# A two-layer-norm, attention and router kernel on eight cores: the head in parts of two tiles, the up weights in two loads, and four smaller rewrites

## The chip, the cores and the metric

The kernel runs as one program on all 8 cores of one Trainium2 chip (two dies of four cores). Nothing is exchanged between cores. The time of a run is the device time in microseconds (us) of the slowest core. Engines are named as the profile names them: PE (matrix products; PEld is its weight load), DVE (vector), ACT (scalar, activation functions), POOL (general purpose) and SP (here only a DMA queue). A q behind a name is the engine's own queue.

## The reference, cut to what matters

The input is `x` of 8 x 1024 tokens of 256 numbers, everything in float32.

```python
xn = layernorm(x)
# attention: a decaying sum over the tokens, one decay per head (16 heads)
S_t = lam * S_{t-1} + k v_t ;  o_t = q . S_t          # v = xn
o   = o * rsqrt(mean(o*o) + eps) * norm_weight ;  attn = o @ o_w.T
# mixture of experts: softmax scores of 8 experts in 4 groups, keep the best 2 groups, take the best 2 experts
scores = softmax(xn @ w_gate.T) ; s = scores + expert_bias
weights, topk_idx = top 2 of s within the 2 best groups
routed_in = xf[flat_idx] * weights                     # the flat indices are expert numbers 0..7
h = silu(grouped(routed_in, w1)) * grouped(routed_in, w3) ; routed_out = grouped(h, w2)
shared = (silu(xf @ sw1.T) * (xf @ sw3.T)) @ sw2.T
out = x + attn + shared.at[topk_idx].add(routed_out)
```

The routed part reads and writes only the first 8 rows of the flattened tokens, since `topk_idx` holds expert numbers. Each core computes the 1024 tokens of one batch in full, and one of those 8 rows. For that row it needs the router's choice of all 8192 tokens.

## The kernel before

**Work of a core.** "Own" tokens are the core's 1024 tokens, in 8 tiles of 128 (two halves `i` of 512, four parts of two tiles). They are normalized, transposed (`xnt`), scanned (`e_sb`), and go through two up products and one down product (`wup`, `wdn`) and the output product (`wo`). The tokens of the other seven batches arrive transposed in 7 pieces of 1 MB (`xt`). They are only multiplied with the gate weights (`route_x`), and their squares with a column of ones (`route_squares`), so that the router's logits can be put right for mean and deviation afterwards on DVE. The router runs in two batches: batch 0 are the first 4096 tokens (own tokens and pieces 1 to 3), batch 1 the others.

**Order.** Each engine runs one list, written out by hand; semaphores tie the lists together. SP issues loads in the order own part 0, own part 1, `wup`, own parts 2 and 3, the pieces, `wdn`, `wo`. ACT issues small loads first (`par`, `ident`, `row`, `cst`).

**Head.** For each part DVE takes the statistics (`layer_norm`, L486 to L492), POOL makes the reciprocal deviation by a power (`token_scale`, L302, L305), ACT normalizes with L383, DVE with L727. PE transposes part by part (L859), ACT copies a half of 512 tokens out of PSUM (`copy_x`, L347), and PE starts the up products (`up_part`, L868). An up part is an output block of 128 columns: `(i, m, n)` is token half, block, and gate or up side; each has two products (k = 0, 1), which the profile shows as two instructions each. When the gate weights stand ready, PE starts the router with the own tokens (`route_own`, L889). In front of this stands a wait for the seventh of the set-up steps of DVE (`C_SETUP`), which is the copy of `p_qk` (L756).

**Middle.** PE alternates router products (L880), up products (L868) and the transposes of the logits (`route_transposes`, L918). `route_mean_squares` (L896) ends batch 0's accumulation, and `copy_logits` (L367) takes it out. DVE then runs for each batch: `route_stats` (L575 to L598, with a Newton iteration of nine steps for the reciprocal deviation), `route_scale` (L604), then, after ACT's `router_exp` (L372), `route_scores` (L611 on), `route_groups`, `route_ranks` (L667 to L694, whose end is `picked`), `own_part`, `route_rows` and `row_parts`. `gate_mul` (L507) multiplies an up block with its gate.

**Second half.** After the row's own gate products (L1016) PE runs `o_part` and `d_part` (L925: out and down products, two tiles each), which ACT drains (`drain_o` L423, `drain_d` L428). Between them stand products for the one row, the count of `picked` (L1049), and the row's shared part (L1059), which waits for POOL's `row_en` (L330). Then DVE makes the routing weights (`weights`, L803 to L814) chunk by chunk, PE transposes them (`weight_transposes`, L1078), DVE copies them (`copy_weights`, L819), PE gathers (L1094), ACT applies silu (L469) and PE reduces (L1109).

The order of ACT and of the vector engine's last part before the change:

```python
            router_exp(1)                        # L416, ahead of drain_o(0)
            drain_o(0)                           # L432
            A.activation(silu_first[:, :], power[:, :], ACT.Silu)
            ...                                  # row_ht, row_rms
            drain_d(0)
            drain_o(1)
```

Of the kernel before, what the change touches and what calls it, by code (L numbers as in the profile page):

```python
# [4 lines left out]
P = 128  # L5
CORES = 8
DIM = 256
KC = DIM // P
SEQ = 1024
TOKENS = CORES * SEQ  # L10
TILE = 512
# [8 lines left out]
SLOT = 32  # L20
# [4 lines left out]
CLOCK_PRODUCTS = 14  # L25
# [9 lines left out]
OWN_PARTS = 4  # L35
OT = NT * TT // OWN_PARTS
ROW_BUFS = 4
RSQRT_GUESS = 1597463007.0

# [6 lines left out]
QK_SETUP, TOP_SETUP, C_SETUP = 1, 4, 7  # L46


def build(nc, x_t, x_own, x_row, small, w_up, w_down, w_o, w1, w2, w3, identity, consts, out_own, out_row):
# [13 lines left out]
    with ctx:  # L63
# [3 lines left out]
        def sem(name):  # L67
# [26 lines left out]
        wup = sb("wup", [P, KC, 512])  # L94
# [32 lines left out]
        silu_first = sb("silu_first", [P, 1])  # L127
# [66 lines left out]
        tp = [[bank[0], bank[1]], [bank[2], bank[3]]]  # L194
# [4 lines left out]
        p_qk, p_wg, p_row = bank[6][:, 0:KC], bank[5][:, 0:EO], bank[2][:, 0:KC * E]  # L199
# [11 lines left out]
        small_in, ident_in, cst_in, up_in, row_in = (  # L211
            sem(n) for n in ("small_in", "ident_in", "cst_in", "up_in", "row_in"))
# [16 lines left out]
        sq_ready = sem("sq_ready")  # L229
# [54 lines left out]
        def _(pool):  # L284
# [13 lines left out]
            def token_scale(i):  # L298
# [9 lines left out]
            token_scale(1)  # L308
            pool.wait_ge(row_step, 4)
# [3 lines left out]
            token_scale(2)  # L313
            token_scale(3)
# [5 lines left out]
            pool.wait_ge(a_step, 3)  # L320
            G.tensor_tensor(a_parts[:, :, 2, :], a_f[:, :].unsqueeze(1).to_broadcast([P, 4, E]),
                            a_h[:, :].bitcast(f32).unsqueeze(1).to_broadcast([P, 4, E]), ALU.subtract)\
                .then_inc(a_step, 1)

# [7 lines left out]
                .then_inc(row_en_ready, 1)  # L332

        @block.scalar
        def _(act):
            act.dma_start(par[:, :], small).then_inc(small_in, 16)
            act.dma_start(ident, identity).then_inc(ident_in, 16)
            act.dma_start(row[:, :], x_row).then_inc(row_in, 16)
            act.dma_start(cst[:, :], consts).then_inc(cst_in, 16)
# [4 lines left out]
            def copy_x(i):  # L344
                for k in range(KC):
                    act.wait_ge(tp_ready, 2 * i + k + 1)
                    A.activation(xnt[:, i, k, :], tp[i][k], ACT.Copy).then_inc(xnt_ready, 1)  # L347
# [21 lines left out]
            def router_exp(b):  # L369
                act.wait_ge(scaled, b + 1)  # L370
                at = slice(CT * BATCHES[b][0], CT * BATCHES[b][1])
                A.activation(prob[:, at, :], prob[:, at, :], ACT.Exp).then_inc(exp_ready, 1)  # L372
# [3 lines left out]
            act.wait_ge(power_set, 1)  # L376
            A.activation(silu_first[:, :], power[:, :], ACT.Silu)
# [8 lines left out]
            normalize(0, [0])  # L386
            normalize(1, [0])
            copy_x(0)
# [3 lines left out]
            normalize(2, range(OT))  # L392
            normalize(3, [0])
            copy_x(1)
            squares(1)
            squares(2)
            silu(0, 0)
            squares(3)
# [17 lines left out]
            router_exp(1)  # L416
# [16 lines left out]
            A.activation(silu_first[:, :], power[:, :], ACT.Silu)  # L433
# [3 lines left out]
            drain_d(0)  # L437
            drain_o(1)
# [33 lines left out]
        def _(dve):  # L472
# [21 lines left out]
            def scan(i):  # L494
# [3 lines left out]
                for k in range(KC):  # L498
                    dve.wait_ge(xnt_ready, 2 * i + k + 1)
# [45 lines left out]

            route_at = [0] * NB
# [21 lines left out]
            def route_stats(b):  # L568
# [14 lines left out]
                mark(b, V.tensor_scalar(nx, x, -0.5, None, ALU.mult))  # L583
# [6 lines left out]
                for _ in range(3):  # L590
                    mark(b, V.tensor_tensor(t, y, y, ALU.mult))
                    after(b)
                    mark(b, V.tensor_tensor(t, t, nx, ALU.mult))
                    after(b)
                    mark(b, V.scalar_tensor_tensor(y, t, 1.5, y, ALU.add, ALU.mult))
                    after(b)
                if b == 0:
                    mark(b, V.memset(tok_rstd[:, 0:OWN_TILES], 1.0))  # L598
                    after(b)
# [624 lines left out]
```

## Time and profile before

| | |
|---|---|
| time, median of 3 runs (lowest, highest) | 78.39 us (78.39, 78.71) |
| time of the profiled execution | 78.31 us |
| span of its slowest core, core 3 | 76.5 us |
| spans of the other cores | 75.4 to 76.3 us |
| granted PE clock | 0.998 to 1.000 on every core |
| busy on core 3 | PE 71.2 us, DVE 59.2 us, ACT 47.6 us, POOL 9.7 us |

The span runs from the first to the last instruction of a core; 1.8 us of the time lie outside it. Times in the profile are in us from the start of the span of core 3. A matmul's end is modelled and matmuls overlap in the pipeline, so a busy PE says only that it is supplied, not that it is at its peak.

### The profile page before, as it was taken

How to read it: one execution, taken by the hardware profiler on the slowest of the kernel's cores; microseconds unless marked ns; L12 is line 12 of the kernel's file. 1: busy time of each engine (PE TensorE's matmuls, PEld its weight loads, DVE VectorE, ACT ScalarE, POOL GpSimd, SP SyncE). 2: the span in 40 equal slices, each digit the busy share in tenths (PEclk: the TensorE clock that was granted, in tenths of full speed). 3: DMA queues.
4: the chain of work that ended last, by engine and by line, in shares of the span. 5: the costliest groups of instructions: out<-in, count | busy, mean ns of one | idle time of the engine just before them, and what ended most of it. 6: DMA issues, size and time to landing. Idle time of an engine off the chain costs nothing.

```text
span 76.5 us, 1901 instructions; the slowest of 8 cores (75.4 to 76.5 us)
## 1 busy us (share of the span) xinstructions
PE 71.2 (93%) x744; PEld 46.1 (60%) x744; DVE 59.2 (77%) x197; ACT 47.6 (62%) x69; POOL 9.7 (13%) x30
## 2 busy tenths in 40 slices
PE   3999896999999999999999999999799999999970
PEld 3999742636553453534453887358486777767750
DVE  2076767899999588699999999999989998982210
ACT  0296655399992959949493759835546644769200
POOL 6017227400000003500000200000700000000000
PEclk9999999999999999999999999999999999999999
DMA  1899999999999899830999894000000024032100
GB/s 13 248 195 276 319 305 276 306 353 351 381 304 347 308 317 349 291 116 11 302 246 296 233 385 173 17 0 0 0 9 4 0 102 172 0 137 107 39 9 1
DMA packets 4681, 13.96 MB, mean 182 GB/s; under 512 B 568, under 2 KB 832, under 8 KB 4544
## 3 DMA queue, kind: packets, MB, share of 16 engines
q1 hardware_dynamic: 4216, 13.63, 55.9%
q10 hardware_dynamic: 456, 0.21, 1.3%
q8 instruction: 6, 0.10, 0.6%
q14 instruction: 3, 0.02, 0.1%
HBM read 12.79 MB, written 1.05 MB: 181 GB/s over the span
## 4 chain that ended last, share of the span: by engine, by line
PE 75%; DMA 10%; POOL 3%; ACT 3%; DVE 2%; SPq 2%; issue 1%; POOLq 0%; DVEq 0%
PE pair L925 18%; PE pair L880 17%; PE pair L868 16%; DMA own<-x_own 10%; PE pair L1109 6%; PE pair L1094 4%; PE pair L1078 3%; PE pair L1036 2%; PE pair L1059 2%; PE pair L948 2%; ACT xn L383 1%; PE pair L859 1%; PE pair L889 1%; PE pair L918 1%; SPq L261 1%
## 5 line engine op out<-in xcount | busy, mean ns | idle before, releaser
L868 PE MATMUL pair<-xnt,wup 128*128 128x512 f32 x32 | 15.9, 611 | 0.0
L469 ACT ACTIVATE xt<-pair 128x1024 f32<-128x1024 f32 (+1 forms) x9 | 8.1, 929 | 3.9 <-PE pair L1094 3.9
L948 PE MATMUL pair<-ones 128*128 128x128 f32 x48 | 8.5, 335 | 1.3 <-DVE ones_b L722 1.3
L948 PEld LDWEIGHTS pair<-ones 128*128 128x128 f32 x48 | 7.6, 243 | 1.5 <-DVE ones_b L722 1.3
L355 ACT ACTIVATE sq_b<-xt 128x2048 f32<-128x2048 f32 x4 | 7.6, 1908 | 1.1 <-DMA xt<-x_t 1.0
L925 PE MATMUL pair<-wdn,xn 128*128 128x256 f32 x32 | 8.1, 392 | 0.0
L925 PE MATMUL pair<-wo,e_sb 128*128 128x256 f32 x32 | 8.0, 389 | 0.0
L868 PEld LDWEIGHTS pair<-xnt,wup 128*128 128x128 f32 x32 | 5.3, 190 | 4.6 <-issue 4.3
L880 PE MATMUL pair<-xt,wgx 128*32 128x256 f32 x112 | 7.4, 382 | 0.0
L925 PEld LDWEIGHTS pair<-wdn,xn 128*128 128x128 f32 x32 | 5.7, 189 | 1.7 <-issue 0.8
L925 PEld LDWEIGHTS pair<-wo,e_sb 128*128 128x128 f32 x32 | 5.7, 190 | 1.1 <-ACT xt L423 0.2
L355 ACT ACTIVATE sq<-xt 128x2048 f32<-128x2048 f32 x3 | 5.7, 1909 | 0.8 <-DMA xt<-x_t 0.8
L486 DVE BATCH_NORM_STATS2 stats<-own 128x6 f32<-128x256 f32 x8 | 3.0, 418 | 3.7 <-DMA own<-x_own 3.7
L880 PEld LDWEIGHTS pair<-xt,wgx 128*32 128x32 f32 x112 | 3.3, 109 | 3.4 <-issue 1.5
L1109 PE MATMUL pair<-xt,ws 128*32 128x128 f32 x128 | 4.9, 278 | 0.0
L383 ACT ACTIVATE xn<-own,shift,rstd 128x256 f32<-128x256 f32 x5 | 2.9, 597 | 2.9 <-POOL shift L305 2.9
L880 PE MATMUL pair<-sq_b,wsq 128*32 128x256 f32 x64 | 4.2, 380 | 0.0
L1094 PE MATMUL pair<-a_blk,ws_tr_sb 64*128 64x256 f32 x32 | 3.7, 322 | 0.0
L1109 PEld LDWEIGHTS pair<-xt,ws 128*32 128x32 f32 x128 | 3.1, 109 | 1.1 <-issue 0.3
L859 PE MATMUL pair<-ident,xn 128*128 128x128 f32 x16 | 2.5, 281 | 1.2 <-ACT xn L383 1.2
L317 POOL TENSOR_TENSOR rms<-rms,power 128x8 f32<-128x8 f32 x1 | 1.6, 1633 | 15.7 <-DVE rms L543 15.7
L428 ACT ACTIVATE xt<-pair 128x512 f32<-128x512 f32 x3 | 1.8, 598 | 2.9 <-PE pair L925 2.9
(182 smaller groups left out, 127.6 us busy)
## 6 DMA issues: line engine op xcount, KB each, us to landing
xt<-x_t SPq DMA_DIRECT2D x7, 1024.0 KB, 17.7
xt<-w SPq DMA_DIRECT2D x4, 512.0 KB, 8.2
own<-x_own SPq DMA_DIRECT2D x4, 256.0 KB, 5.8
sq<-w SPq DMA_DIRECT2D x1, 1024.0 KB, 12.7
out_own<-own SPq DMA_DIRECT2D x4, 256.0 KB
wup<-w_up SPq DMA_DIRECT2D x1, 512.0 KB, 7.6
wdn<-w_down SPq DMA_DIRECT2D x1, 256.0 KB, 21.4
wo<-w_o SPq DMA_DIRECT2D x1, 256.0 KB, 18.8
```

The lines of the kernel that those rows point to most:

```text
L355: A.activation(sq_of[a][:, :, h * HALF:h * HALF + HALF], xt[:, :, HALF * j:HALF * j + HALF], ACT.Square).then_inc(sq_ready, 1)
L383: A.activation(xn[:, n, :], own[:, n, :], ACT.Identity, bias=shift[:, n:n + 1], scale=rstd[:, n:n + 1]).then_inc(xn_ready[i], 1)
L469: A.activation(s_rows[:, n % ROW_BUFS, part], z[n % 2][:, part], ACT.Silu).then_inc(row_act_ready, 1)
L486: V.bn_stats(stats[:, t, :], own[:, t, :]).then_inc(stat_step, 1)
L859: last = T.transpose(tp[i // 2][k][:, (at + t) * P:(at + t + 1) * P], xn[:, OT * i + t, k * P:(k + 1) * P], ident)
L868: last = T.matmul(up[i][2 * m + n], wup[:, k, cols], xnt[:, i, k, :], start=(k == 0), stop=(k == KC - 1))
L880: last = T.matmul(to[:, halves, :], w[:, SLOT * slot:SLOT * slot + SLOT], groups[:, c, halves, :], start=(start and j == 0), stop=(stop an ...
L925: last = T.matmul(bank_of[:, t * DIM:(t + 1) * DIM], rows_of(t, k), w[:, k, :], start=(k == 0), stop=(k == KC - 1))
L948: T.matmul(bank[6][:, 0:P], ones[:, :], ones[:, :], start=True, stop=True)
L1078: last = T.transpose(p_wst[:, j * P:(j + 1) * P], ws[:, t:t + 4, :].rearrange("p t r -> p (t r)"), ident)
L1094: last = T.matmul(z[n % 2][:, u * TILE + j * DIM:u * TILE + (j + 1) * DIM], ws_t[q][rows_u, at * P:(at + 1) * P], a_blk[rows_u, :, :].rear ...
L1109: last = T.matmul(p_acc[SLOT * c:SLOT * c + SLOT, :], ws[:, 8 * n + j, :], s_rows[:, n % ROW_BUFS, at * HID:(at + 1) * HID], start=(n == 0 ...
```

## The change

- **Head.** `wup` is loaded in two halves (block m = 0 on SP's queue between own parts 1 and 2, block m = 1 on ACT's queue between `row` and `cst`). Transposes, copies and up products of the first half of the own tokens go in parts of two tiles: `up_part` takes a range of tokens. All four up parts of the first 256 tokens now stand ahead of the transposes of part 2, the later 256 tokens behind. `copy_x` copies both k of a part at once. The vector engine takes part 2's and part 3's statistics ahead of the row's, and its scan of the first half (`scan(0)`) ahead of the copy of `p_qk`. `p_qk` moves to the bank of the router's logits.
- **Squares.** For piece 4 the vector engine adds the squares of the two k (`sum_squares`), and PE multiplies one instead of two.
- **Deviations.** The Newton iteration has seven steps in place of nine, with a factor that the exponential takes back.
- **Ranks.** Three operations of `route_groups` and `route_ranks` write in the order of memory and read strided, where they wrote strided before.
- **Order.** `router_exp(1)` stands behind `drain_d(0)`, with its table loaded behind `drain_o(0)`; POOL makes `row_en` ahead of its part of `a_parts`; the vector engine makes `place` first and the other row values of batch 1 after the weights of chunks 0 and 1; additions of drained parts move behind weight copies; router and up products are interleaved anew.

```diff
@@ sync, scalar: loads
-                    sp.dma_start(wup[:, :, :], w_up.rearrange("p (k n) -> p k n", k=KC)).then_inc(up_in, 16)
+                    sp.dma_start(wup[:, 0, :, :, :], w_up[0].rearrange("p (k n h) -> p k n h", k=KC, n=2))\
+                        .then_inc(up_in[0], 16)
...
             act.dma_start(row[:, :], x_row).then_inc(row_in, 16)
+            act.dma_start(wup[:, 1, :, :, :], w_up[1].rearrange("p (k n h) -> p k n h", k=KC, n=2)).then_inc(up_in[1], 16)
             act.dma_start(cst[:, :], consts).then_inc(cst_in, 16)
@@ scalar
-            router_exp(1)
...
             drain_o(0)
-            A.activation(silu_first[:, :], power[:, :], ACT.Silu)
+            A.activation(exp_first[:, :], power[:, :], ACT.Exp)
...
             drain_d(0)
+            router_exp(1)
+            A.activation(silu_first[:, :], power[:, :], ACT.Silu)
             drain_o(1)
@@ vector
+            def sum_squares(j):
+
+                dve.wait_ge(sq_ready, j)
+                at = slice(HALF * (j % 2), HALF * (j % 2) + HALF)
+                s = sq_of[j // 2]
+                V.tensor_tensor(s[:, 0, at], s[:, 0, at], s[:, 1, at], ALU.add).then_inc(sq_added, 1)
...
-                mark(b, V.scalar_tensor_tensor(r[:, :, 0:4].rearrange("p t i -> p i t"), by_j[:, :, :, 0], -1.0,
-                                               by_j[:, :, :, 1], ALU.mult, ALU.subtract))
+                mark(b, V.scalar_tensor_tensor(r[:, :, 0:4], by_j[:, :, :, 0].rearrange("p i t -> p t i"), -1.0,
+                                               by_j[:, :, :, 1].rearrange("p i t -> p t i"), ALU.mult, ALU.subtract))
...
-                low = r_pairs[:, :, 0, :].rearrange("p x i -> p i x")
-                mark(b, V.tensor_tensor(low, low, pairs_j, ALU.subtract))
+                low = r_pairs[:, :, 0, :]
+                mark(b, V.tensor_tensor(low, low, pairs_j.rearrange("p i x -> p x i"), ALU.subtract))
...
+            scan(0)
             dve.wait_ge(qk_sum, 1)
             done(V.tensor_copy(c_col[:, :], p_qk))
...
-            scan(0)
             scan(1)
...
             read_mean_squares()
+            sum_squares(4)
+            route_scores(0)
             gate_mul(0, 1)
-            route_scores(0)
...
             weights(0)
             weights(1)
+            route_rows(1)
+            row_parts(1)
...
             copy_weights(1)
             weights(2)
-            add_o_parts(slice(4, 6))
+            add_d_parts(slice(0, 4))
             copy_weights(2)
             weights(3)
@@ tensor
+            up_part(0, 0, 0, tokens=early)
+            up_part(0, 0, 1, tokens=early)
             transposes(1)
+            pe.wait_ge(up_in[1], 16)
+            up_part(0, 1, 0, tokens=early)
+            pe.wait_ge(setup, TOP_SETUP)
+            up_part(0, 1, 1, tokens=early)
+            transposes(2)
+            pe.wait_ge(cst_in, 16)
+            T.matmul(p_qk, heads, qk[:, :], start=True, stop=True).then_inc(qk_sum, 1)
+            pe.wait_ge(xnt_ready, 2)
+            up_part(0, 0, 0, tokens=late)
             transposes(3)
+            up_part(0, 0, 1, tokens=late)
             pe.wait_ge(setup, C_SETUP)
...
             route_x(3)
+            up_part(0, 1, 0, tokens=late)
             route_squares(3)
             route_mean_squares()
-            up_part(0, 1, 1, [0])
+            up_part(0, 1, 1, [0], tokens=late)
             route_transposes(0)
-            up_part(0, 1, 1, [1])
+            up_part(0, 1, 1, [1], tokens=late)
             route_x(4, start=True)
-            route_squares(4)
             pe.wait_ge(silu_ready, 1)
             up_part(1, 0, 0)
             route_x(5)
-            route_squares(5)
-            route_x(6)
             pe.wait_ge(h_ready, 1)
             up_part(1, 0, 1)
-            route_squares(6)
+            route_squares(4)
+            route_x(6)
+            route_squares(5)
             route_x(7)
-            route_squares(7, stop=True)
             pe.wait_ge(silu_ready, 2)
             up_part(1, 1, 0, [0])
+            route_squares(6)
+            route_squares(7, stop=True)
+            up_part(1, 1, 0, [1])
             route_transposes(1)
-            up_part(1, 1, 0, [1])
             up_part(1, 1, 1)
```

## Rows read from the trace of the kernel before

**Rows 1.** The chain of waits that ended last, head: start us, us, what.

```profile
2.10 7.91 DMA own<-x_own
...
17.24 1.00 PE pair L889 x16
```

**Rows 2.** The same chain, middle of the span.

```profile
24.23 1.06 PE pair L868 x2
...
25.72 0.86 PE pair L868 x2
26.58 1.86 PE pair L880 x32
...
30.36 2.73 PE pair L880 x48
...
41.80 0.57 PE pair L1016 x16
42.37 1.92 PE pair L925 x8
```

**Rows 3.** The same chain, where batch 1 of the router meets PE.

```profile
55.43 0.65 PE pair L1059 x32
...
58.01 0.65 PE pair L1078 x4
```

**Rows 4.** Loads of the own parts, by tile: issue and landing.

```profile
L261 SPq DMA_DIRECT2D own<-x_own x4: 391/418/429, 0.7 to 2.6; - x4
...
DMA to landing us min/median/max: 3.4/5.8/8.5
```

**Rows 5.** The load of `cst`, by tile: issue and landing.

```profile
L339 ACTq DMA_DIRECT2D cst<-consts x1: 358/358/358, 2.4 to 2.4; - x1
...
DMA to landing us min/median/max: 8.0/8.0/8.0
```

**Rows 6.** DVE in the head, in order of time: start us, us.

```profile
7.97 0.16 DVE L737 TENSOR_SCALAR lam<-lam 128x2 f32<-128x2 f32 x1
...
8.37 0.42 DVE L740 BATCH_NORM_STATS2 row_stats<-row 8x6 f32<-8x256 f32 x1
...
11.45 0.75 DVE L486 BATCH_NORM_STATS2 stats<-own 128x6 f32<-128x256 f32 x2
...
13.64 0.77 DVE L727 TENSOR_SCALAR xn<-own,mean_var,rstd 128x256 f32<-128x256 f32 x1 [0.58 <-POOL rstd L302]
...
14.86 2.33 DVE L501 TENSOR_TENSOR_SCAN e_sb<-lam,xnt 128x512 f32<-128x512 f32 x2
```

**Rows 7.** DVE and ACT around the router's two batches, in order of time.

```profile
31.25 0.42 DVE L611 TENSOR_REDUCE total<-prob 128x32 f32<-128x256 f32 x1 [0.79 <-ACT prob L372]
...
45.23 0.44 ACT L372 ACTIVATE prob<-prob 128x288 f32<-128x288 f32 x1 [0.93 <-DVE prob L604]
...
46.31 0.41 DVE L611 TENSOR_REDUCE total<-prob 128x32 f32<-128x256 f32 x1
...
48.12 0.60 ACT L428 ACTIVATE xt<-pair 128x512 f32<-128x512 f32 x1
...
54.06 0.43 DVE L694 TENSOR_TENSOR picked<-rank,cst 128x256 bf16<-128x256 bf16 x1
```

**Rows 8.** Groups of instructions by form: busy us, mean ns of one.

```profile
L684 DVE SCALAR_TENSOR_TENSOR rank<-xt 128x128 bf16<-128x128 bf16 x2 | 1.5, 732 | 0.0
...
L539 DVE TENSOR_TENSOR xt<-xt 128x1024 f32<-128x1024 f32 x1 | 1.2, 1226 | 0.0
...
L595 DVE SCALAR_TENSOR_TENSOR tok_rstd<-newton_t,tok_rstd 128x32 f32<-128x32 f32 x6 | 1.2, 192 | 0.2
...
L689 DVE TENSOR_TENSOR rank<-rank,xt 128x128 bf16<-128x128 bf16 x2 | 0.9, 444 | 0.0
...
L680 DVE TENSOR_TENSOR xt<-xt 128x128 bf16<-128x128 bf16 x2 | 0.6, 289 | 0.0
...
L709 DVE SCALAR_TENSOR_TENSOR row_w<-own_rank,cst,prob 128x32 f32<-128x32 f32 x2 | 0.5, 268 | 0.0
```

More of the change, by code:

```diff
@@ L308, in _ @@
             token_scale(1)
+            token_scale(2)
+            token_scale(3)
             pool.wait_ge(row_step, 4)
@@ L344, in copy_x @@
             def copy_x(i):
-                for k in range(KC):
-                    act.wait_ge(tp_ready, 2 * i + k + 1)
-                    A.activation(xnt[:, i, k, :], tp[i][k], ACT.Copy).then_inc(xnt_ready, 1)
+                at = OT * P * (i % 2)
+                act.wait_ge(tp_ready, i + 1)
+                A.activation(xnt[:, i // 2, :, at:at + OT * P], tp[i], ACT.Copy).then_inc(xnt_ready, 1)
             def squares(j):
@@ L384, in normalize @@
                                  scale=rstd[:, n:n + 1]).then_inc(xn_ready[i], 1)
-            normalize(0, [0])
+            normalize(0, range(OT))
+            copy_x(0)
             normalize(1, [0])
-            copy_x(0)
+            act.wait_ge(power_set, 1)
+            A.activation(silu_early[:, :], power[:, :], ACT.Silu)
+            copy_x(1)
+            normalize(2, range(OT))
+            normalize(3, [0])
             act.wait_ge(row_step, 6)
@@ L391, in _ @@
                 .then_inc(row_norm, 1)
-            normalize(2, range(OT))
-            normalize(3, [0])
-            copy_x(1)
+            copy_x(2)
+            copy_x(3)
             squares(1)
             squares(2)
+            squares(3)
             silu(0, 0)
-            squares(3)
             silu(0, 1)
@@ L735, in _ @@
             normalize(1, [1])
-            dve.wait_ge(decay_exp, 1)
-            done(V.tensor_scalar(lam[:, :], lam[:, :], 1.0, None, ALU.add))
-            done(V.reciprocal(lam[:, :], lam[:, :]))
+            layer_norm(2)
+            dve.wait_ge(zeros_set, 4)
+            dve.wait_ge(gate_mean, 1)
+            done(V.tensor_copy(top[:, 0:EO], p_wg))
+            layer_norm(3)
             dve.wait_ge(row_in, 16)
@@ L910, in route_squares @@
                 a, h = j // 2, j % 2
-                pe.wait_ge(sq_ready, j)
-                route_products(a, [wsq[:, :]] * KC, [sq_of[a][:, k, :] for k in range(KC)], slice(h, h + 1),
+                halves = range(KC)
+                if j in SUMMED:
+                    pe.wait_ge(sq_added, SUMMED.index(j) + 1)
+                    halves = range(1)
+                else:
+                    pe.wait_ge(sq_ready, j)
+                route_products(a, [wsq[:, :] for _ in halves], [sq_of[a][:, k, :] for k in halves], slice(h, h + 1),
                                stop=stop).then_inc(sq_routed, 1)
@@ L1180 @@
     shared = {
-        "w_up": rows(np.concatenate([np.asarray(L0_ffn_sw1).T, np.asarray(L0_ffn_sw3).T], axis=1)),
+        "w_up": np.stack([rows(np.concatenate([np.asarray(w).T[:, m * HID:(m + 1) * HID]
+                                               for w in (L0_ffn_sw1, L0_ffn_sw3)], axis=1)) for m in range(2)]),
         "w_down": rows(np.asarray(L0_ffn_sw2).T),
```

126 lines of the change are left out of this document (59 added, 67 removed).

## The prediction

> **What bounds the kernel now.** I read the chain of waits first. It begins with the load of own part 2, which lands at 2.10 + 7.91 = 10.01, goes through that part's normalization to PE, and from there stays on PE almost to the end [rows 1 to 3]. The reader is to see in it one joint, the router's start on the own tokens at 17.24 (L889, "router start" below). All PE work behind it hangs on that time. The chain alone hides a second bound, so I read the vector engine in order of time next. It waits 0.79 for batch 0's exponential until 31.25, and from there to the end of `picked` at 54.06 + 0.43 = 54.49 no idle time is shown for it: 23.24 of work on end [rows 7]. PE meets it there: it counts `picked`, then stands until 55.43 for POOL's `row_en`, and reaches the weight transposes at 58.01 [rows 3]. So before 58 the kernel has two bounds of equal length, and a saving on one alone is worth nothing. About 0.5% (0.39 us) is what a measurement can tell from no change.
>
> **Head.** Part 3 was issued at 2.6 and landed 8.5 later, at 11.0 [rows 4]; `cst` landed at 2.4 + 8.0 = 10.4 [rows 5], between part 2 and part 3, though three small loads alone stood ahead of it in its queue. I read this as two queues taking turns, one load each. Then the second half of `wup` takes the turn that `cst` had, `cst` goes behind part 3, and part 2 passes half of `wup`. Part 3 gains what `cst` took behind part 2, 10.4 - 10.0 = about 0.3, an estimate from these rows: 10.7. It gains nothing if the queues mix differently (11.0), and up to 1.0 more if the half on ACT's queue falls behind it altogether (parts 2 and 3, 256 KB each as that half is, landed 1.0 apart, 10.0 and 11.0); I take 10.7.
>
> From part 3's arrival on, before, its normalization on DVE (L727) starts 13.64 - 11.45 = 2.19 later, because it waits for POOL; the row's statistics (8.37 on, 0.8) fit into that wait [rows 6]. Now follow 0.41 to 0.77 of normalization (0.41 taken: no memory fill of POOL runs beside it), two small steps on `lam` (8.37 - 7.97 = 0.40), as much again for the two on the gate weights, the scan of the first half 2.33, the copy of `p_qk` with its hand-over 0.2. Sum 5.9 [rows 6]. Behind that copy PE may start the router: 10.7 + 5.9 = 16.6, against 17.24: **-0.6**. PE itself is ready earlier. It fills the wait for part 2 with four half up parts (8 products of half a block, 3.4), copies and normalization end near 12.8, and transposes and two late halves bring it to 15.75. So it waits 0.85 for a vector engine that now scans first. The work left behind the router start is the same (six blocks of up products were done before, two whole and two half up parts now), so only the start moves.
>
> **PE from the router start to the row's gate products.** Before: 41.80 + 0.57 - 17.24 = 25.13 [rows 1, 2]. An up product behind router products costs 1.06, behind transposes 0.86: 0.20 for the return. Router blocks of 16: 32 take 1.86, 48 take 2.73, so one is 0.87 and the entry behind up products 0.12 [rows 2]. The summed squares drop half a block: -0.43. The new interleaving has six stays in the router behind up products in place of four: 2 x 0.20 + 2 x 0.12 = +0.64. The logits' copy is now covered by half a product only: +0.1. Together **+0.3**; bounds -0.3 (the returns cost nothing) and +0.4. The end of L1016 is at 16.6 + 25.4 = 42.1, before 42.37.
>
> **Deviations, squares and gate on the vector engine, batch 0.** Two chained steps less, with the little idle time between them, are 2 x (0.192 + 0.2 / 6) = 0.45 (L595) [rows 8]; the addition is 1.23 (L539) [rows 8] and lies in the 0.79 of idle and what the iteration gave; `gate_mul` goes behind the scores: +0.7. All this ends in front of batch 1's exponential, and whether it counts depends on what is late there.
>
> **Exponential of batch 1.** Before, it ran at 45.23 as soon as it was scaled, and the scores began at 46.31 [rows 7]. Now it stands behind `drain_d(0)`, so behind PE: from 42.1, `o_part(0)` 1.92, the row's five small products 0.54, `d_part(0)` as long as the other, 1.9, the drain 0.60, the exponential 0.44 and hand-overs: 5.4, so scores at **47.5** [rows 2, 7]. ACT's own way (drain, table load, two small copies) is as long. The vector engine is done with its work ahead of the scores at about 46.31 + 0.7 (the gate) - 0.5 (batch 0's ranks, below) - 0.45 = 46.1 and then waits 1.4. What the deviations and batch 0's ranks save disappears in this wait: **+1.2** on `picked`.
>
> **Ranks.** Batch 1 alone counts. L684 writes with a step of 16 bytes and takes 732 ns, L689 with 8 bytes 444; L680 reads strided, writes straight and takes 289 for as many elements [rows 8]. At that price the three gain 0.66. Against this speaks a strided read of 32 elements, L709, with 268. Its excess over a plain one of that length (L595) is 76 ns, part of it its pointer operand; put on 128 elements it is 0.3 at most over the operations of the three whose reads are strided. Half of that taken off leaves -0.5; bounds -0.66 and, if a strided read costs as L684's write does, +0.44. `picked` ends at 47.5 + (54.49 - 46.31) - 0.5 = 55.2, before 54.49.
> The Trainium skill ("Advanced Engine Details and Errata", SBUF Cachelines) says that memory is read in lines of 16 bytes and that a stream with a new line at each access is slower. The new reads step by 128 bytes, so by that rule the cost moves from the write to the read and the sum ends near 79.7; L709, with a step of 36 bytes, shows little of it.
>
> **From `picked` to the end.** POOL's `row_en` no longer stands behind `a_parts`, so PE does not wait until 55.43: the way from `picked` to the weight transposes shrinks from 58.01 - 54.49 = 3.52 to 3.1 (0.55 to the row's products, 0.65, 1.92) [rows 2, 3]: **-0.4**. Moving four row operations behind the weights makes the vector engine's way 2.6, so PE is last and their 0.9 buys nothing more. The transposes start at 58.3. Behind them one edit costs: between the weight copies of chunks 1 and 2 stands an addition of 1024 elements, 1.23, where one of half the length stood (L539) [rows 8]: 0.6 more if nothing waited there, nothing if the copy behind it waits for PE as long; I take **+0.2** in front of the last transposes. The addition is off the path elsewhere, and the stores, later by some 2 us, end beside the final products.
>
> **Sum.** Router start -0.6, PE +0.3, exponential +1.5 (5.4 for 46.31 - 42.37 = 3.9), ranks -0.5, `row_en` -0.4, tail +0.2, with roundings +0.4: 78.31 + 0.4 = **78.7** (the profiled run lies 0.08 below the median of 78.39).
>
> **Rivals.**
> *Faster: PE, not the copy of `p_qk`, sets the router start.* If part 3 lands by 9.8, the start is 15.75 and all behind it 0.9 earlier: 77.8, and 77.4 if the ranks and the tail also come at their better bounds (0.16 and 0.2). For it: part 2 passes 256 KB, and part 3 of other cores may be earlier. Against: the slowest core counts, and the bytes ahead of part 3 barely change. It decides from 0.8 on.
> *Same: the returns cost nothing*, because PE loads weights ahead; then PE gives 0.6 back to each later step: 78.1.
> *Slower: the strided reads cost as the writes did*, in `route_ranks(1)`: 0.9 more than taken, 79.7; it decides from 0.1 on.
> *The halves do not do what they are for*: the second half of `wup` lands after PE wants it (11.0). The router start has 0.85 of slack, so only a landing past 11.9 costs; `cst` came at 10.4 from that place. Too unlikely for a chance of its own.
>
> **Chances.** Forecast (78.3 to 79.1) 0.50, of which 0.29 lies within 0.5% of 78.39 (78.0 to 78.8) and 0.21 above; returns free 0.13 (same); faster head 0.27; slow reads 0.10. So faster 0.27, same 0.42, slower 0.31. The range takes in the faster head down to 77.4 and leaves out most of the slow reads and the head's best ends: 77.4 to 79.4.
>
> **What would show it.** Right: a wait of DVE for ACT ahead of the second L611 of over a microsecond; PE idle ahead of the first router products, ended by the copy of `p_qk`; no wait of PE for POOL ahead of the row's shared part; PE waiting for `picked`; L684's successor near 0.35. Wrong: the router start below 16.0, no wait at that exponential, or the successors of L684 and L689 over 0.6.

## The result, and the profile after

The changed kernel takes 79.02 us (median of 6 runs, 78.89 to 79.14), the kernel before on the same chip 78.39 (6 runs). The ratio is 1.0082, 95% interval 1.0054 to 1.0109: slower by 0.8%. The forecast was 78.7, with 77.4 to 79.4 as its range. The profiled execution took 79.13; its span is 77.3, on core 4 (before: 76.5, on core 3).

The first fence is the chain of waits of the changed kernel on core 4, head and middle (start us, us, what). It answers to [rows 1, 2].

```profile
0.72 4.23 DMA own<-x_own
...
10.02 1.97 PE pair L892 x8
...
16.26 0.86 PE pair L892 x4
17.13 1.00 PE pair L913 x16
...
22.80 1.06 PE pair L892 x4
23.86 1.00 PE pair L904 x16
24.86 0.48 PE pair L920 x8
...
25.44 0.60 ACT l_sb L370
...
26.09 0.66 PE pair L947 x4
26.75 0.43 PE pair L892 x2
27.18 1.00 PE pair L904 x16
...
40.15 0.44 PE pair L947 x4
```

The chain no longer begins with part 2 but with part 0 (landed at 4.95). From the first up product at 10.02 PE works without a gap into the router start at 17.13: no wait for the copy of `p_qk` is in it. Other cores differ. On core 7, whose router start at 17.01 is almost as late, PE does wait for that copy:

```profile
17.01 1.07 PE L913 MATMUL pair<-xnt,wgx 128*32 128x256 f32 x16 [0.54 <-DVE c_col L779]
```

On cores 0 to 3 and 7 the copy ends 0.06 ahead of the router start; on cores 4 to 6 it ends 0.2 to 1.0 ahead. Back on core 4, from 25.34 the chain follows the copy of the logits: the half product that PE has beside it is too short to cover it.

The same chain further on, where the two batches meet; it answers to [rows 2, 3].

```profile
42.88 1.94 PE pair L954 x8
44.90 0.84 ACT xt L427 x2
45.76 1.28 ACT L437
47.05 0.20 ACT exp_first L437
...
47.43 0.49 ACT xt L432
47.91 0.34 ACT prob L375
48.28 0.43 DVE total L631
...
55.40 0.43 DVE picked L714
55.88 0.40 PE pair L1080 x4
...
56.40 0.58 PE pair L1090 x32
```

Before, this stretch of the chain (core 3) stayed on PE from 42.37 to 52.38. Only then did it leave PE, through ScalarE's drain of a down part and POOL's small operations up to `row_en`, and come back at 55.43:

```profile
53.46 0.40 POOL a_parts L321
```

So my reading that the chain stays on PE "almost to the end" passed over 3 us of it. Now it leaves PE at the first output part, passes through ScalarE's queue (first drain, table load, the row's copies, drain of the down part, exponential) and then through the whole of batch 1's scores and ranks on the vector engine. The order of time on DVE and PE in the same kernel shows the two waits that belong to it; it answers to [rows 7]:

```profile
44.79 1.28 DVE L513 TENSOR_TENSOR xn<-xn,pair 128x512 f32<-128x512 f32 x2
48.28 0.42 DVE L631 TENSOR_REDUCE total<-prob 128x32 f32<-128x256 f32 x1 [2.21 <-ACT prob L375]
...
47.10 1.89 PE L954 MATMUL pair<-wo,e_sb 128*128 128x256 f32 x8
...
55.88 0.40 PE L1080 MATMUL pair<-picked,ones_b 128*128 128x128 bf16 x4 [0.95 <-DVE picked L714]
```

The successors of L684 and L689 [rows 8], by form:

```profile
L704 DVE SCALAR_TENSOR_TENSOR rank<-xt 128x128 bf16<-128x128 bf16 x2 | 0.8, 400 | 0.0
...
L709 DVE TENSOR_TENSOR rank<-rank,xt 128x128 bf16<-128x128 bf16 x2 | 0.6, 284 | 0.0
...
L702 DVE TENSOR_TENSOR rank<-xt 128x128 bf16<-128x128 bf16 x2 | 0.4, 219 | 0.0
```

The time of a kernel is that of its latest core, and the latest core need not be the same one. So I took six times from the traces of all eight cores. "Products" is the start of the row's gate products (L1016 before, L1047 after), "count" PE's count of `picked`.

| us, eight cores | before | after |
|---|---|---|
| router start, mean (latest) | 16.95 (17.52) | 16.48 (17.06) |
| router start to products | 24.55 to 24.56 | 25.17 to 25.18 |
| products to batch 1's scores | 3.7 to 4.6 | 6.04 to 6.05 |
| scores to the end of `picked` | 8.1 to 8.2 | 7.5 to 7.6 |
| count to the last row value | 19.6 to 19.9 | 19.36 to 19.38 |
| router start to the last row value | 56.7 to 57.3 | 58.18 to 58.21 |

The head gives 0.5 back, the stretch behind it takes 0.9 to 1.5. In the changed kernel the last line is one number on all cores: the whole rest of the kernel hangs on the router start.

### The profile page after: what moved, and what is told of

Its sections match the earlier page's. It is cut to its first block, busy times and chain, and to the rows that moved or that the text cites. A ratio compares the mean times of both kernels' runs of the same rounds, so it can differ in the third digit from the quotient of the medians.

```text
span 77.3 us, 1904 instructions; the slowest of 8 cores (76.2 to 77.3 us)
## 1 busy us (share of the span) xinstructions
PE 70.4 (91%) x746; PEld 47.8 (62%) x746; DVE 57.4 (74%) x193; ACT 47.8 (62%) x71; POOL 10.8 (14%) x30
## 4 chain that ended last, share of the span: by engine, by line
PE 63%; DVE 16%; ACT 7%; DMA 5%; issue 3%; POOL 1%; ACTq 0%; DVEq 0%
PE pair L892 19%; PE pair L904 16%; PE pair L954 7%; DMA own<-x_own 5%; PE pair L1140 4%; PE pair L886 3%; PE pair L1125 3%; PE pair L1090 2%; PE pair L1109 2%; ACT L437 2%; PE pair L977 2%; ACT xn L384 1%; PE pair L947 1%; PE pair L913 1%; DVE own L522 1%
## 5 line engine op out<-in xcount | busy, mean ns | idle before, releaser
L892 PE MATMUL pair<-xnt,wup 128*128 128x256 f32 (+1 forms) x48 | 16.5, 467 | 0.3 <-ACT xnt L350 0.3
L892 PEld LDWEIGHTS pair<-xnt,wup 128*128 128x128 f32 x48 | 8.2, 190 | 4.9 <-issue 4.4
L977 PE MATMUL pair<-ones 128*128 128x128 f32 x42 | 7.5, 338 | 1.3 <-DVE ones_b L745 1.3
L977 PEld LDWEIGHTS pair<-ones 128*128 128x128 f32 x42 | 6.7, 245 | 1.5 <-DVE ones_b L745 1.3
L320 POOL TENSOR_TENSOR rms<-rms,power 128x8 f32<-128x8 f32 x1 | 2.5, 2544 | 15.7 <-DVE rms L549 15.7
L305 POOL TENSOR_TENSOR rstd<-var_eps,power 128x2 f32<-128x2 f32 x4 | 2.8, 699 | 7.8 <-DVE neg_mean L498 7.8
L427 ACT ACTIVATE xt<-pair,rms 128x256 f32<-128x256 f32 x6 | 2.5, 466 | 2.2 <-PE pair L954 2.2
```

The source lines that it names most:

```text
L305: G.tensor_tensor(rstd[:, at], var_eps[:, at], power[:, :].to_broadcast([P, OT]), ALU.pow)\
L892: last = T.matmul(up[i][2 * m + n][:, tokens], wup[:, m, k, n, :], xnt[:, i, k, tokens], start=(k == 0), stop=(k == KC - 1))
L977: T.matmul(bank[6][:, 0:P], ones[:, :], ones[:, :], start=True, stop=True)
```

## The experiments

Twelve kernels, three groups of four; each group ran on one chip beside the kernel before. The number to compare in the traces is router start to end, since it leaves out which core had its tokens late. The kernel before took 78.34 to 78.89 us in the three groups, so medians are compared within a group, and ratios of different groups only with their intervals.

| kernel | median us | before beside it | ratio, 95% interval |
|---|---|---|---|
| `a_exp` | 78.10 | 78.89 | 0.9906, 0.9874 to 0.9938 |
| `a_order` | 78.71 | 78.89 | 0.9970, 0.9940 to 0.9999 |
| `a_exp_order` | 77.53 | 78.89 | 0.9833, 0.9786 to 0.9879 |
| `a_ccol` | 78.94 | 78.89 | 1.0014, 0.9983 to 1.0044 |
| `again` (the changed kernel) | 79.08 | 78.72 | 1.0056, 1.0034 to 1.0078 |
| `b_exp` | 80.76 | 78.72 | 1.0254, 1.0223 to 1.0286 |
| `b_row` | 78.64 | 78.72 | 0.9982, 0.9953 to 1.0012 |
| `a_mid` | 78.28 | 78.72 | 0.9949, 0.9927 to 0.9971 |
| `a_exp_tail` | 78.18 | 78.34 | 0.9984, 0.9959 to 1.0010 |
| `a_ranks` | 79.62 | 78.34 | 1.0166, 1.0132 to 1.0199 |
| `best1` | 77.18 | 78.34 | 0.9854, 0.9824 to 0.9884 |
| `best2` | 77.25 | 78.34 | 0.9866, 0.9835 to 0.9898 |

**The exponential ahead of the drains again (`a_exp`).**

```diff
+            router_exp(1)
             act.wait_ge(rms_ready, 1)
             drain_o(0)
-            A.activation(exp_first[:, :], power[:, :], ACT.Exp)
+            A.activation(silu_first[:, :], power[:, :], ACT.Silu)
...
             drain_d(0)
-            router_exp(1)
-            A.activation(silu_first[:, :], power[:, :], ACT.Silu)
             drain_o(1)
```

> The changed kernel with batch 1's exponential back ahead of the drain of the first output part. Theory: all of the changed kernel's end hangs on this exponential. In its trace PE stands 0.95 us for `picked`, and the vector engine stands 2.21 us for the exponential. Without the second wait `picked` comes 2.2 earlier, PE reaches the count by its own work 1.1 earlier (12.54 behind the start of the row's gate products, as on cores of the kernel before where it does not wait), and from there all is as it was: 1.0 less, 78.0. Rival 1, the drains that now stand behind the exponential hold PE's next products up: half or more is given back, 78.5 or above. Rival 2, the row values or the transposes of the weights take the place of the wait at once: about 78.8.

The ratio falls from 1.0082 to 0.9906. Router start to end is 57.08 to 57.12 on all cores, 1.1 less. On the same chip its median lies 0.84 below that of `a_ccol`, which shows no gain over the changed kernel (below). The order of time on DVE and PE of core 4 shows neither wait any more:

```profile
44.97 1.28 DVE L512 TENSOR_TENSOR xn<-xn,pair 128x512 f32<-128x512 f32 x2
46.16 0.41 DVE L630 TENSOR_REDUCE total<-prob 128x32 f32<-128x256 f32 x1
...
53.06 1.89 PE L953 MATMUL pair<-wo,e_sb 128*128 128x256 f32 x8
54.79 0.39 PE L1079 MATMUL pair<-picked,ones_b 128*128 128x128 bf16 x4
```

PE reaches the count 12.54 behind the products by its own work, and the drains that now stand behind the exponential cost it nothing. The vector engine gains 2.1, the end 1.1: the difference is slack between the two engines. Rivals 1 and 2 fall.

**Straight behind the table load (`a_mid`): whose wait was it?**

```diff
             drain_o(0)
-            A.activation(exp_first[:, :], power[:, :], ACT.Exp)
+            router_exp(1)
             act.wait_ge(row_h_tr, 1)
...
             drain_d(0)
-            router_exp(1)
```

> The changed kernel with batch 1's exponential straight behind its table load, ahead of the row's small copies and the drain of the down part. Theory A, the wait ends with ScalarE's own queue (drain 0.84, table load 1.28): the scores start 0.7 earlier, 5.3 behind the row's gate products, and the end comes 0.7 earlier, 78.3, 0.1% below the kernel before at most. Theory B, the wait ends with PE's down part and the table load is hidden beside it: the scores then start as soon as they are scaled and multiplied, some 4.3 behind the row's gate products, and the end comes 0.95 to 1.1 earlier, as with the exponential ahead of all drains.

ScalarE of core 3, in order of time:

```profile
44.74 0.84 ACT L427 ACTIVATE xt<-pair,rms 128x256 f32<-128x256 f32 x2 [1.38 <-PE pair L953]
45.59 1.28 ACT L375 ACT_TABLE_LOAD   x1
46.89 0.44 ACT L375 ACTIVATE prob<-prob 128x288 f32<-128x288 f32 x1
```

The scores start 5.3 behind the products, the vector engine still waits 1.3, and router start to end is 57.45, 0.74 less than in the changed kernel; the medians of `a_mid` and `again`, on one chip, differ by 0.80. That is theory A: the drain of the first output part and the table load behind it hold the exponential, and PE's down part does so no earlier than they do.

**The same edit on the kernel before (`b_exp`).** The edit is the one that `a_exp` takes back, made in the kernel before.

> The kernel before with one edit of the change: batch 1's exponential behind the drain of the first down part, its table loaded behind the first drain. Theory: `picked` then comes 8.18 us (old ranks) behind scores that start 6.05 behind the row's gate products, and PE, which before counted `picked` 12.5 to 12.8 behind these products, waits for it: the row's shared part starts at 6.05 + 8.18 + 0.5 = 14.7 in place of 13.4 to 13.7, and the end moves by 1.1 to 1.3: 1.4 to 1.6% slower. Rival: the drains that the exponential no longer holds up give part of it back, or the wait lies in the slack between PE and the vector engine as on the cores whose PE is late: 0 to 0.5% slower.

Slower by 2.5%, more than either theory. In this profile and in that of `b_row`, cores 0 to 3 show a mean granted clock of 0.91 to 0.92 from 17 to 25 us, between the levels of 2.4 and 1.2 GHz, after 1.00 from 10 to 17 us with PE busy for 6.4 to 7.0 of these 7 us, and on seven of these eight cores 0.5 to 0.6 more from router start to products. So I read cores 4 to 7, which stay at 1.00. From router start to end it is 58.8 to 58.9 there, 1.8 to 2.2 more than before. PE of core 5, in order of time:

```profile
56.68 0.40 PE L1051 MATMUL pair<-picked,ones_b 128*128 128x128 bf16 x4 [1.59 <-DVE picked L696]
...
57.71 1.99 PE L927 MATMUL pair<-wdn,xn 128*128 128x256 f32 x8
60.14 0.66 PE L1080 MATMUL pair<-ident,ws 128*128 128x128 f32 x4 [0.44 <-DVE ws L816]
```

There are two waits: 1.59 for `picked`, and 0.44 for the weights, since here the row's values still stand ahead of them. So the changed kernel's other edits make the late exponential cheaper than it is alone. In `b_exp` PE counts `picked` 14.30 behind the products, in the changed kernel 13.65: that is the old ranks (scores to `picked` 8.20 for 7.54). From the count to the end it is 19.90 for 19.37: the row's values in front of the weights and the old order of the additions.

**POOL's order and the row's values alone (`b_row`).**

```diff
@@ gpsimd: the part of a_parts goes behind row_en
@@ vector
-            route_rows(1)
-            row_parts(1)
+            route_places(1)
...
-            dve.wait_ge(row_ready, 2 * NB)
+            dve.wait_ge(row_ready, 3)
             weights(0)
             weights(1)
+            route_rows(1)
+            row_parts(1)
+            dve.wait_ge(row_ready, 2 * NB)
```

> The kernel before with POOL's `row_en` ahead of its part of `a_parts` and the row's values of batch 1 behind the first two chunks of weights. Theory: PE then reaches the row's shared part 0.43 behind its count, as in the changed kernel, in place of 0.8 to 1.1, and nothing behind it waits for the vector engine: 0.4 to 0.5 less from router start to end, 0.5 to 0.6% faster. Rival: the row values, now between the second chunk and the additions, hold up the copies of the weights by as much: within 0.2%.

No difference that can be measured. On core 5 the router start is 17.54, against 17.52 on core 5 before, so times can be set side by side. PE no longer stands for `row_en`, and the first weight transposes start at 57.48 (before 57.85). But the last ones start at 66.26 (before 66.25). PE, in order of time:

```profile
54.64 0.39 PE L1054 MATMUL pair<-picked,ones_b 128*128 128x128 bf16 x4
...
55.07 0.43 PE L1064 MATMUL pair<-wdn,row_ht 128*32 128x64 f32 x16
...
57.48 0.60 PE L1083 MATMUL pair<-ident,ws 128*128 128x128 f32 x4
...
62.29 0.50 PE L1099 MATMUL pair<-a_blk,ws_tr_sb 64*128 64x256 f32 x4 [0.31 <-DVE ws_tr_sb L821]
...
66.26 0.66 PE L1083 MATMUL pair<-ident,ws 128*128 128x128 f32 x4
```

So the rival has the amount right. The vector engine of the same core shows where the 0.37 went, and PE now waits 0.31 for it: it works without idle time from the count to the second chunk's copy (L821), with both long additions in between.

```profile
58.95 0.22 DVE L836 TENSOR_TENSOR row_y<-pair,row_res 128x64 f32<-128x64 f32 x1
59.09 1.22 DVE L510 TENSOR_TENSOR own<-own,xt 128x1024 f32<-128x1024 f32 x1
60.41 1.23 DVE L515 TENSOR_TENSOR own<-own,xt 128x1024 f32<-128x1024 f32 x1
61.55 0.68 DVE L821 CAST ws_tr_sb<-pair 128x512 fp32r<-128x512 f32 x1
```

In this trace the vector engine is early on every core (scores 3.7 behind the products). In that of the kernel before it is so on cores 5 to 7 only. What the edit is worth where the vector engine is late, as on core 3 before, this run does not show.

**The additions in their old order (`a_exp_tail`).** `a_exp`, and besides:

```diff
             add_o_parts(slice(0, 4))
+            add_d_parts(slice(0, 4))
             copy_weights(1)
             weights(2)
-            add_d_parts(slice(0, 4))
+            add_o_parts(slice(4, 6))
             copy_weights(2)
             weights(3)
-            add_o_parts(slice(4, 6))
-            copy_weights(3)
             add_d_parts(slice(4, 6))
+            copy_weights(3)
```

> The changed kernel with the exponential ahead of the drains, as in the fastest single edit so far, and besides with the additions of drained parts back in the order of the kernel before (both long ones ahead of the second weight copy). My forecast priced the new order of the additions at 0.2 of loss, so taking it back would gain 0.2: 77.9 where the exponential alone gave 78.1. The traces of the other runs say the opposite: from PE's count of `picked` to the end 19.37 us with the new order, 19.61 with the old one behind the same early row values. By that 0.25 is lost: 78.35, and the weight copies of the second and third chunk wait for the vector engine.

From count to end 19.61 to 19.63 on all cores, against 19.37 in `a_exp`; router start to end 57.33 to 57.34 against 57.08. The new order of the additions gains 0.25. In `a_exp` the vector engine reaches the second chunk's copy early and waits for PE; on core 4:

```profile
59.24 1.21 DVE L516 TENSOR_TENSOR own<-own,xt 128x1024 f32<-128x1024 f32 x1
...
61.31 0.69 DVE L841 CAST ws_tr_sb<-pair 128x512 fp32r<-128x512 f32 x1 [0.85 <-PE pair L1108]
```

**The ranks as before (`a_ranks`).** The three `rearrange` go back to the output.

> The changed kernel with the three operations of the ranks written strided again. Forecast: batch 1's ranks are on the path because the exponential is late, so 0.5 comes back on `picked` and on the end; the row groups say 0.64 (scores to `picked` 7.54 us for 8.18): 79.6, 0.8% above the changed kernel. Rival: PE waits for the vector engine anyway and the row values or weights take the difference up, under 0.2. Batch 0's share, as much again, goes into the wait for the exponential (2.05 becomes 1.4) in both cases.

Router start to end 58.75 to 58.77, 0.57 more; PE waits 1.5 for `picked` where it waited 0.95, and the wait for the exponential falls from 2.05 to 1.6. The forecast's account holds for batch 1; batch 0 gives 0.45, somewhat less than batch 1.

**The copy of `p_qk` first (`a_ccol`).**

```diff
-            scan(0)
             dve.wait_ge(qk_sum, 1)
             done(V.tensor_copy(c_col[:, :], p_qk))
+            scan(0)
```

> The changed kernel with the copy of `p_qk` ahead of the first half's scan. My forecast had the router start set by this copy behind the scan, with 0.85 of idle PE ahead of it: by that 0.8 less, 78.2. The trace of the changed kernel shows PE without a gap up to the router start on three cores, among them the slowest, and 0.1 to 0.5 of idle on the other five: by that 0 to 0.2 less, 78.8 to 79.0, and the router start of those five cores comes earlier by their idle time only.

The copy now runs 1.7 to 2.1 ahead of the router start on every core, and the router start is where it was: 16.52 in the mean, 16.40 in `again`. On core 4, vector engine and PE in order of time:

```profile
14.99 0.16 DVE L778 COPY c_col<-pair 128x2 f32<-128x2 f32 x1 [0.49 <-PE pair L1001]
...
10.05 1.97 PE L892 MATMUL pair<-xnt,wup 128*128 128x256 f32 x8 [0.33 <-ACT xnt L350]
...
17.09 1.07 PE L913 MATMUL pair<-xnt,wgx 128*32 128x256 f32 x16
```

From the first up product to the router start it is 7.04 on four cores here, on seven cores in `again` (7.04 to 7.05), and on cores 4 to 6 of the first trace. That is PE's own work, and where nothing else is late, the latest core of the first trace among them, it sets the router start. The copy behind the scan is not far off, though: in the traces of the changed order it holds PE for 0.15 to 0.54 on three cores of the first, one of `again`, six of `a_exp` and five of `a_mid`.

> The changed kernel itself, beside the other kernels of this group on one chip. From router start to end 58.2 us on every core, as in its first trace; against the kernel before 0.5 to 1.1% slower. If instead the ratio comes out near 1.000, the other group's copy-first kernel (1.0014) gained nothing and the difference between chips is what it showed; if it comes out at 1.008, that edit gained some 0.5 us.

The changed kernel measured a second time is 0.56% slower than the kernel before, with 58.18 to 58.20 from router start to end on all cores. The times (78.94 beside 79.08, ratios whose intervals overlap) show no gain that could be told from none.

**Fewer turns between router and up products (`a_order`, `a_exp_order`).** A late half block goes in front of the router start, and behind it:

```diff
             route_x(3)
-            up_part(0, 1, 0, tokens=late)
             route_squares(3)
             route_mean_squares()
-            up_part(0, 1, 1, [0], tokens=late)
+            up_part(0, 1, 1, tokens=late)
             route_transposes(0)
-            up_part(0, 1, 1, [1], tokens=late)
...
             route_x(5)
+            route_squares(5)
+            route_x(6)
+            route_squares(4)
             up_part(1, 0, 1)
-            route_squares(4)
-            route_x(6)
-            route_squares(5)
+            route_squares(6)
             route_x(7)
+            route_squares(7, stop=True)
             up_part(1, 1, 0, [0])
-            route_squares(6)
-            route_squares(7, stop=True)
-            up_part(1, 1, 0, [1])
             route_transposes(1)
+            up_part(1, 1, 0, [1])
             up_part(1, 1, 1)
```

> The changed kernel with the router and up products in fewer, longer turns: one late half block goes in front of the router start, the other stays whole in front of the first transposes, and batch 1 has two turns of up products inside the router in place of three. Theory: two returns to up products at 0.20, two entries at 0.12 and the exposed copy of the logits cost about 0.6 between router start and row products; since everything behind hangs on PE through the drain ahead of the exponential, the end moves by as much: 78.4. Rival, the wait is only moved (squares or pieces come too late for the longer turns): less than 0.2 gained, 78.8 or more.

> Both edits of the two kernels beside it. Theory: the exponential no longer hangs on PE, so PE's own work sets the end and both savings count: 1.0 + 0.6 = 1.6 less, 77.4, which is below the kernel before. Rival, the vector engine is the bound as soon as the exponential is not late: its work up to `picked` then ends no earlier than in the kernel with the exponential alone, and the sum stops at 77.8 to 78.0.

`a_order` gains less than the 0.6 that was expected where it can be compared on one chip: 78.71 beside 78.94 of `a_ccol`. Against the ratios of the changed kernel on other chips it is 0.9% to 1.1% faster, so the size is open. From first up product to products it is 32.02 in the mean of its cores, for 32.48 in the changed kernel, but on its slowest core 33.28 for 33.33, as cores stand up to 0.87 for squares and pieces. With the exponential moved too, on one chip, 0.57 is gained on `a_exp` (77.53 beside 78.10): there the two savings add up. From first up product to products the changed kernel takes 32.2 on its best cores, `a_exp_order` 31.2; products to end is 31.9 to 32.0, for 31.9 in `a_exp`. But on some cores the longer turns meet data that is not there yet: core 0 of `a_exp_order` stands 1.26 for piece 6, in order of time on PE.

```profile
32.10 1.07 PE L903 MATMUL pair<-xt,wgx 128*32 128x256 f32 x16 [1.26 <-DMA xt<-x_t]
```

**Piece 6 behind one more up block (`best1`), and one turn more for the last squares (`best2`).**

```diff
             route_x(5)
             route_squares(5)
-            route_x(6)
             route_squares(4)
             up_part(1, 0, 1)
+            route_x(6)
             route_squares(6)
             route_x(7)
@@ best2 besides
-            route_squares(7, stop=True)
             up_part(1, 1, 0, [0])
-            route_transposes(1)
+            route_squares(7, stop=True)
             up_part(1, 1, 0, [1])
+            route_transposes(1)
             up_part(1, 1, 1)
```

> Exponential ahead of the drains and long turns as in the kernel with both edits, but piece 6's products behind one more block of up products, since that kernel's slowest core stood 1.26 us for this piece. Theory: the pieces' arrival is the next bound, and this wait goes into the up products: the slowest core's end 0.5 to 1 earlier, 76.9. Rival: the wait comes back at the next piece or at the squares of the last one, which stand where they stood: 77.5, as with both edits.

> As the kernel beside it, with the last piece's squares behind another half up block too, one turn more (0.32 by the price of a return and an entry). Theory: on the cores that stood 0.83 for these squares the wait goes: 0.5 less than its cost on them, 0.3 more on the others; 76.9 to 77.2 where the squares are the bound, and 0.3 above the kernel beside it where they are not.

`best1` is the fastest median of all, 77.18, 1.5% below the kernel before and some 2% below the changed one; its runs lie within 76.99 to 77.33, those of `a_exp_order` within 77.06 to 78.02 on another chip. By ratio `a_exp_order` is ahead (0.9833 for 0.9854), and the intervals overlap, so it is not settled which of the two is faster; the slowest core from first up product to products is 32.05 in `best1`, 32.72 in `a_exp_order`. From first up product to products it is 31.47 to 31.48 on five cores, 31.8 in `best2` on seven: the extra turn costs 0.33 there. The 0.83 that it was to save did not arise: in `best1` only core 5 stands for these squares, 0.29. On that core, its slowest, the chain of waits begins with the pieces:

```profile
10.06 23.95 DMA xt<-x_t
34.09 1.92 ACT sq_b L358
36.05 1.07 PE pair L903 x16
```

## Why the forecast held, and which of its steps did not

The sign and the main cause were right: 78.7 was forecast and 79.02 came, through the exponential. Of the size it was about half: on the profiled run +0.4 was forecast and +0.8 came (on the median +0.3 and +0.6). From core 3 before to core 4 after the steps stand so:

| step | forecast | measured |
|---|---|---|
| router start | -0.6 | -0.11 (means -0.47) |
| router start to products | +0.3 | +0.62 |
| products to batch 1's scores | +1.5 | +1.46 |
| ranks | -0.5 | -0.64 |
| from `picked` on | -0.4, +0.2 | -0.53 (-0.25 on cores that PE bounds) |
| sum | +0.4 | +0.80 |

The steps miss by 0.8 to the slow side (the first two) and by 0.5 to the fast side (the last two). That the time came so near is in part these misses cancelling, which is luck.

**Two bounds of equal length: right.** `b_row` takes 0.37 out of PE's way and nothing comes of it; `a_exp` gives the vector engine 2.1 and the end moves by 1.1.

**Head: the size right in the mean, the cause wrong.** The load's gain of 0.3 is not shown. The last part landed 7.95 behind its issue before and 7.66 after, means of eight cores, but over all traces it is 7.81 to 7.95 in the three kernels with the old loads and 7.56 to 8.15 in the eleven with the new ones. What moved is PE's start: the first up product comes at 9.18 in the mean, before at 10.05 (9.09 to 9.37 and 10.05 to 10.21 over all traces), and PE's way from there is 0.5 longer (at its shortest 7.04, before 6.52). So -0.47 beside the forecast's -0.6 is in part luck. The step that failed is "PE itself is ready earlier ... So it waits 0.85 for a vector engine that now scans first". PE starts its up products when part 0 is normalized and needs 7.04 from there, and on cores 4 to 6 that is longer than the vector engine's way. On the other five PE does stand for the copy, but 0.2 to 0.5 and not 0.85. I priced PE's way from part 2 on core 3 and had no term for part 0. On core 4 it landed 4.2 behind its issue (core 3: 2.7), so that core came out the latest and the gain from slowest core to slowest core shrank to 0.1 (from latest router start to latest it is 0.46). The rival named PE as the bound, but took it to be the earlier one.

**Router start to products: the sign right, half the size.** The prices of a turn hold: return 0.20 (1.06 for 0.86), entry 0.13 (1.00 for 0.87), and `best2`'s one turn more cost 0.33 where 0.32 was priced. The mis-sized term is the logits' copy, taken at 0.1. From 25.34 (the end of the mean squares) to 27.18 the chain takes 1.84. A half product with its return (0.43 + 0.20), transposes as at 40.15 (0.44) and another half (0.43) would be 1.50: so 0.34 is lost to the copy, in the wait and in transposes that then take 0.66. With 0.34 in place of 0.1 the terms give 0.55 of the 0.62. The Trainium skill ("TensorEngine Tiling (Array Packing)", Key Properties) says that a change of the tiling mode drains TensorE. Router products here are on tiles of 128*32, up products on 128*128, and every change of sides between router start and products shows such a price; the 0.2 and 0.13 are this case's figures for it. Whether a drain is what takes them no run here shows.

**Exponential: 5.4 from the end of the products to the scores, measured 5.41** (48.28 - 42.87). The vector engine was free at 46.07 (forecast 46.1), but its wait was 2.05 to 2.21 instead of 1.4, as router start and PE put the scores at 48.28 instead of 47.5. So its work ended 3.2 behind the products where 4.0 was forecast, and the 46.1 is right by chance. What I called "behind PE" is ScalarE's own queue, as `a_mid` shows; I had said that this way is as long, and PE's down part ends at about 47.1, 0.2 to 0.3 ahead of the drain, so the two do lie close; that a sum along the wrong way comes out to 0.01 is owed to that. The Trainium skill ("ScalarE: Activation LUTs", What ACT_TABLE_LOAD costs) gives 1283 ns for a table load and some 1380 more for a drain at every switch. The load in the trace is 1.28, but from the end of the drain ahead of it (45.74) to the next function's start (47.05) pass only 1.31. Here the measurement decides: a switch costs 1.3. By the page's sum of 2.66 the scores would come, as an estimate, about 1.35 later than they do.

**Ranks: -0.5, measured -0.64 on `picked` and 0.57 on the end.** The rest of the 0.64 is core 3's: scores to `picked` takes 8.18 there and 8.10 in `a_ranks`. The strided read cost little: 400 ns for 732 and 284 for 444. The rule of the Trainium skill on lines of 16 bytes ("Advanced Engine Details and Errata", SBUF Cachelines) would have moved the cost to the read. In these rows most of it was bound to the strided write and is gone; the excess of L709 over a straight operation of its length is at most 0.07 (284 beside 219 of L702). L704 is 0.18 above L702, another kind of operation; how much of that is its strided read is not shown. (The rival's sum, with 0.44 for -0.5, gives 79.6 and not 79.7.)

**From `picked` on: the sum near, its parts wrong.** The -0.4 of `row_en` and the row's values is worth nothing where the vector engine is early (`b_row`). On core 3, where it was late, the count to the last row value shrinks by 0.53 (19.90 to 19.37); 0.25 of this is the additions, and the other 0.28 (19.90 to the 19.62 of `a_exp_tail`) I put down to the row's edits, argued and not tested alone. The new order of the additions, which I priced at +0.2, gains 0.25 (`a_exp_tail`). I priced what the edit puts in front of the third chunk's copy and left out what it takes away in front of the second: 1.23 of addition on an engine without idle time there.

**Not tested alone:** the added squares and the shorter iteration. In the changed kernel the vector engine waits 2.05 to 2.21 behind them, so what they save on it cannot count there, as forecast.

## What to carry to other kernels

An operation that is moved behind a drain inherits that queue's whole way, its table load too. What this costs at the end is the wait minus the slack of the engine that waits next, and neither is seen from the moved operation alone. An order edit has two prices, one for what now stands in front of each consumer and one for what no longer does. And for a start that hangs on loads, price each engine's way from its own first load, on the core where that load is late.

## What was not expected of the hardware

Alternating between products on 128*32 and on 128*128 tiles cost 0.33 us for each turn inside the router. The write with a step of 16 bytes (128 elements of two bytes, 732 ns) cost 332 ns more than the same operation with a strided read and a straight write. A switch of ScalarE's function cost 1.31, the load included. And once PE's order was tightened, the stream of pieces (the last one landed at 34.0) became the bound on the slowest core of `best1`: there a further saving in the head would have to move the loads first.
